# Head sums as matmuls with the products moving under a held sliding 0/1 mask

**Profiler page.** The page is one execution under the profiler, slowest core; times in us unless marked ns, Lnnn a source line. Parts: engine busy times, 40 slices in busy tenths (PEclk is TensorE's granted clock), DMA queues, the critical chain, the costliest instruction groups (busy, mean ns, idle before and its releaser), DMA issues.

```text
span 1426.2 us, 24362 instructions
## 1 busy us (share of the span) xinstructions
PE 1109.3 (78%) x5574; PEld 852.9 (60%) x5575; DVE 726.3 (51%) x1623; ACT 474.3 (33%) x1142; POOL 565.5 (40%) x602
## 2 busy tenths in 40 slices
PE   1965899899999989999998999957635311999980
PEld 0433678676767767677776767746423101888870
DVE  2667435556465546546556565776475630122215
ACT  0232114343344334344333434434222211333330
POOL 3000676454545445454554545670000464233330
PEclk9889657877778779787788778968675555999995
DMA  4112444332333233333333323320000144577758
GB/s 128 53 59 66 110 124 117 94 94 79 92 88 97 83 80 106 86 91 90 96 87 94 95 80 105 106 55 1 0 23 0 54 149 159 176 232 226 231 187 269
DMA packets 99891, 148.40 MB, mean 104 GB/s; under 512 B 18279, under 2 KB 73826, under 8 KB 99779
## 3 DMA queue, kind: packets, MB, share of 16 engines
q0 software_dynamic: 26400, 74.13, 18.2%
q1 hardware_dynamic: 67763, 71.53, 16.6%
q10 hardware_dynamic: 5616, 1.34, 0.4%
HBM read 121.67 MB, written 25.27 MB: 103 GB/s over the span
## 4 chain that ended last, share of the span: by engine, by line
PE 64%; DVE 15%; issue 7%; DMA 5%; DVEq 4%; ACT 2%; SPq 2%; POOL 1%; POOLq 0%; ACTq 0%
PE banks L982 22%; PE banks L969 10%; PE banks L956 10%; PE banks L1085 6%; PE banks L942 3%; PE banks L1107 3%; DVE arena L1311 2%; DMA expert_rows<-arena,big 2%; DVEq L1314 2%; DVE acc L1319 2%; DVE xs L1608 1%; DMA arena<-expert_rows 1%; PE banks L1046 1%; DMA arena<-in_edge_attr_dram 1%; DVE peak L1340 1%
## 5 line engine op out<-in xcount | busy, mean ns | idle before, releaser
L549 POOL DMA_INDIRECT arena<-node_tab,src_col x440 | 425.9, 968 | 510.6 <-PE banks L982 268.0
L982 PE MATMUL banks<-arena,hot 128*128 128x264 f32 x880 | 328.1, 537 | 75.0 <-DVE arena L1311 37.5
L982 PEld LDWEIGHTS banks<-arena,hot 128*128 128x128 f32 x880 | 217.1, 258 | 167.9 <-issue 122.8
L673 ACT ACTIVATE renc<-banks 128x512 f32<-128x512 f32 x220 | 119.7, 596 | 332.4 <-PE banks L942 332.4
L969 PEld LDWEIGHTS banks<-head_mask,renc 128*128 128x128 f32 x1760 | 226.0, 208 | 2.8 <-issue 0.2
L956 PE MATMUL banks<-hotT,big 128*128 128x256 bf16 x1320 | 211.4, 322 | 16.6 <-DVE hotT L1298 8.3
L969 PE MATMUL banks<-head_mask,renc 128*128 128x4 f32 x1760 | 222.9, 259 | 0.0
L956 PEld LDWEIGHTS banks<-hotT,big 128*128 x1320 | 152.3, 117 | 79.3 <-issue 37.1
L1304 DVE SCALAR_TENSOR_TENSOR renc<-renc,a_col,banks 128x512 f32<-128x512 f32 x220 | 156.0, 744 | 57.7 <-PE banks L956 46.4
L1319 DVE TENSOR_TENSOR acc<-acc,banks 128x264 f32 x220 | 93.9, 427 | 151.3 <-PE banks L982 115.9
L1311 DVE TENSOR_TENSOR arena<-arena 128x1024 f32<-128x1024 f32 x110 | 147.9, 1345 | 29.4 <-ACT arena L709 29.4
(11 more groups left out here) (275 smaller groups left out, 873.4 us busy)
## 6 DMA issues: line engine op xcount, KB each, us to landing
arena<-in_L_ffn_expert_w_dram SPq DMA_DIRECT2D x96, 256.0 KB, 3.1
drel_b<-drel_log SPq DMA_DIRECT2D x55, 256.0 KB
arena<-expert_rows SPq DMA_DIRECT2D x32, 264.0 KB, 3.8
arena<-node_tab,src_col POOLq DMA_INDIRECT x440
node_tab<-arena SPq DMA_DIRECT2D x25, 132.0 KB, 1.7
xs<-in_x_dram SPq DMA_DIRECT2D x1, 3072.0 KB
big<-y_rows SPq DMA_DIRECT2D x4, 768.0 KB, 9.3
arena<-y_rows SPq DMA_DIRECT2D x4, 768.0 KB, 10.2
```

What stands on the lines that cost most here:

```text
L549: pool.indirect_dma_start(out=ring[:, k % RING, j, :], out_offset=None, in_=node_tab[:, :], in_offset=bass.IndirectOffsetOnAxis(ap=src_col ...
L673: act.activation(renc[:, u % RB, a, :], bank[a], ACT.Relu).then_inc(s_relu, 1)
L982: t = mm(bank[6 + k][:, 0:CA], hot[:, u % 2, at:at + P], ring[:, 2 * u + k, j, :], start=j == 0, stop=j == 1)
```

**Starting point.**

- time, median of 3: 1433.69 us (1423.77 to 1450.51)
- profiled execution: 1428.02 us
- its span: 1426.2 us
- TensorE matmul busy: 1109.3 us, 78%
- TensorE weight load busy: 852.9 us, 60%
- VectorE busy: 726.3 us, 51%
- ScalarE busy: 474.3 us, 33%
- GpSimd busy: 565.5 us, 40%
- mean granted clock of TensorE: 0.776

**Task.**

```python
x, src, dst, edge_attr            # (3125, 256), 50000 edges, 3 edge features
H, D = 8, 32
h = (layernorm(x) @ W.T).reshape(n, H, D)
alpha = einsum('ehd,hd->eh', h[src], a_src) + einsum('ehd,hd->eh', h[dst], a_dst)
enc = relu(edge_attr @ edge_W.T + edge_b).reshape(-1, H, D)
alpha = alpha + sum(enc * h[dst], axis=-1)            # per edge, per head
alpha = where(alpha >= 0, alpha, 0.2 * alpha)
ex = exp(alpha - segment_max(alpha, dst)[dst])
attn = ex / maximum(segment_sum(ex, dst)[dst], 1e-10)
x = x + segment_sum(h[src] * attn[..., None], dst).reshape(n, H * D) + bias
# then, on layernorm(x): router (256 -> 128 -> 6), top 2 of 6 experts,
# each expert three layers of 256 x 256, weighted sum added to x
```

**Change tried.** The head sums used to hold the products as weights (128 channels x 128 edges) and move a mask of four columns, which leaves sums with edges on partitions. Now a mask of 128 columns is held, which is zero but for the eight columns of the block at hand (a slice of `by_head` that slides by eight with each block), and 256 edges of products are moved. The results of a batch's 16 blocks are accumulated in PSUM and form the transposed logits at once. The gathered source logits are copied by ScalarE (`collect`) and added by TensorE with the identity (`add_logits`), so the transpose `turn_logits` is gone; the leaky rectifier now comes after it, on VectorE (`leak`). The batch chain uses banks 4 and 5 alternately. To make room, three small tensors become bf16 and the router's first weights are loaded after the pair loop.

```diff
--- before.py
+++ after.py
@@ -45,7 +45,7 @@
 KE = NPROD * EF + NPROD
 NPAIR = NK // 2
 LAGP = PB + PB // 2
-NLINK = 11
+NLINK = 12
 RING = 2 * BS
 RB = 2
 RU = 4
...
@@ -244,7 +244,7 @@
         hot = sb("hot", [P, 2, 4 * P])
         resets = sb("resets", [P, SL + 1], BF16)
         reset_x = sb("reset_x", [P, EB + 1], BF16)
-        al = sb("al", [P, 2, P])
+        al = sb("al", [P, EB])
         so_far = sb("so_far", [P, 2 * P])
         peak = sb("peak", [P, 2 * P])
         erow = sb("erow", [1, 2, H, BS + 1])
@@ -255,9 +255,10 @@
         frow = sb("frow", [1, 2, H])
         carry_c = sb("carry_c", [P, 2])
         scale = sb("scale", [P, H])
-        cut = sb("cut", [1, NKP + 1])
-        cut_next = sb("cut_next", [1, NBAT, BS])
-        steps = sb("steps", [1, NBAT, 2, BS + 1])
+        by_head = sb("by_head", [P, 2, (2 * BS - 1) * H])
+        cut = sb("cut", [1, NKP + 1], BF16)
+        cut_next = sb("cut_next", [1, NBAT, BS], BF16)
+        steps = sb("steps", [1, NBAT, 2, BS + 1], BF16)
         at_first = sb("at_first", [P, NBAT])
         not_first = sb("not_first", [P, NBAT])
         ones = sb("ones", [P, P])
...
@@ -684,6 +684,11 @@
                 act.wait_ge(s_dist, pp + 1)
                 act.activation(lanes, lanes, ACT.Relu, bias=1.0, scale=-1.0).then_inc(s_oh, 1)
 
+            def collect(c, b, gathered):
+                act.wait_ge(s_g[b], gathered)
+                act.activation(peak[:, :].rearrange("p (j l h) -> p j l h", j=2, l=BS), logits_of(b).rearrange("p l j h -> p j l h"),
+                               ACT.Copy).then_inc(s_lg, 1)
+
             def boundaries(c):
                 if not first(c):
                     act.wait_ge(s_dif, c)
@@ -706,7 +711,7 @@
                 act.wait_ge(s_exT, c + 1)
                 act.sem_inc(s_gate_act, 1)
                 for j in range(2):
-                    a = act.activation(logits_of(b)[:, :, j, :], bank[5][:, (2 + j) * P:(3 + j) * P].rearrange("p (l h) -> p l h", l=BS), ACT.Copy)
+                    a = act.activation(logits_of(b)[:, :, j, :], bank[4 + b][:, (2 + j) * P:(3 + j) * P].rearrange("p (l h) -> p l h", l=BS), ACT.Copy)
                 a.then_inc(s_exc, 1)
 
             def step_pair(i, u):
@@ -718,6 +723,8 @@
                 if inside(p, PB, PB * (NBAT + 1)):
                     if u % PB == 0:
                         boundaries(c)
+                        whole = 2 * BS * 16 * (i + u // PB)
+                        collect(c, 1 - u // PB, whole - (NKP - NK) * 32 if isinstance(p, int) and p > NPAIR else whole)
                     if u % PB == 1:
                         expand(c)
                     if u % PB == 2:
...
 
             act.wait_ge(s_acc, NK)
             act.dma_start(flat(b3_all[:, :, :]), expert_b3.rearrange("e c -> (e c)").partition_broadcast(P)).then_inc(s_b3, 16)
-            act.wait_ge(s_wt2, 16 * (1 + 2 * NE + 4))
+            act.dma_start(rw1[:, :, :], router_w1.rearrange("(a p) f -> p a f", p=P)).then_inc(s_b3, 16)
+            act.wait_ge(s_wt2, 16 * (1 + 2 * NE + 3))
 
...
@@ -959,16 +967,22 @@
 
             def add_heads(p, u, c):
                 pe.wait_ge(s_prod, 2 * p + 2)
-                if u % PB == 0 and not (isinstance(p, int) and p < PB):
-                    pe.wait_ge(s_link, NLINK * c + 1)
+                if u % PB == 0 and not (isinstance(p, int) and p < 2 * PB):
+                    pe.wait_ge(s_exc, c)
                 pe.sem_inc(s_gate_pe, 1)
                 for k in range(2):
-                    for j in range(2):
-                        at = j * P + (u % PB * 2 + k) * H
-                        for a in range(2):
-                            t = mm(bank[4][:, at + 4 * a:at + 4 * a + 4], renc[:, u % RB, a, k * EB + j * P:k * EB + (j + 1) * P],
-                                   head_mask[:, a, 4 * a:4 * a + 4], start=True, stop=True)
+                    l = u % PB * 2 + k
+                    for a in range(2):
+                        t = mm(bank[4 + u // PB][:, 0:EB], by_head[:, a, (BS - 1 - l) * H:(2 * BS - 1 - l) * H],
+                               renc[:, u % RB, a, k * EB:(k + 1) * EB], start=l == 0 and a == 0, stop=False)
                 t.then_inc(s_red, 1)
+
+            def add_logits(c, b):
+                pe.wait_ge(s_lg, c + 1)
+                pe.sem_inc(s_gate_pe, 1)
+                for j in range(2):
+                    t = mm(bank[4 + b][:, j * P:(j + 1) * P], peak[:, j * P:(j + 1) * P], ident[:, :], start=False, stop=j == 1)
+                t.then_inc(s_alT, 1)
 
             def aggregate(pp, u):
                 pe.wait_ge(s_oh, pp + 1)
@@ -982,34 +996,25 @@
                         t = mm(bank[6 + k][:, 0:CA], hot[:, u % 2, at:at + P], ring[:, 2 * u + k, j, :], start=j == 0, stop=j == 1)
                     t.then_inc(s_agg, 1)
 
-            def turn_logits(c):
-                pe.wait_ge(s_al, c + 1)
-                if not first(c):
-                    pe.wait_ge(s_exc, c)
-                pe.sem_inc(s_gate_pe, 1)
-                for j in range(2):
-                    t = pe.transpose(bank[5][:, j * P:(j + 1) * P], al[:, j, :], ident[:, :])
-                t.then_inc(s_alT, 1)
-
-            def turn_ends(c):
+            def turn_ends(c, b):
                 pe.wait_ge(s_ends, c + 1)
                 pe.sem_inc(s_gate_pe, 1)
-                pe.transpose(bank[5][0:1, 2 * P:3 * P], so_far[:, 2 * P - 1:2 * P], ident[:, :])
-                pe.transpose(bank[5][0:1, 3 * P:4 * P], peak[:, 0:1], ident[:, :]).then_inc(s_erow, 1)
-
-            def turn_carry(c):
+                pe.transpose(bank[4 + b][0:1, 2 * P:3 * P], so_far[:, 2 * P - 1:2 * P], ident[:, :])
+                pe.transpose(bank[4 + b][0:1, 3 * P:4 * P], peak[:, 0:1], ident[:, :]).then_inc(s_erow, 1)
+
+            def turn_carry(c, b):
                 pe.wait_ge(s_crow, c + 1)
                 pe.wait_ge(s_f, c + 1)
                 pe.sem_inc(s_gate_pe, 1)
                 for r in range(2):
-                    pe.transpose(bank[5][:, 2 * P + r:2 * P + r + 1], crow[0:1, r, :], ident[0:1, 0:1])
-                mm(bank[5][:, 2 * P + H:2 * P + 2 * H], ones[0:1, :], frow[0:1, 1, :], start=True, stop=True).then_inc(s_ccol, 1)
-
-            def turn_back(c):
+                    pe.transpose(bank[4 + b][:, 2 * P + r:2 * P + r + 1], crow[0:1, r, :], ident[0:1, 0:1])
+                mm(bank[4 + b][:, 2 * P + H:2 * P + 2 * H], ones[0:1, :], frow[0:1, 1, :], start=True, stop=True).then_inc(s_ccol, 1)
+
+            def turn_back(c, b):
                 pe.wait_ge(s_ex, c + 1)
                 pe.sem_inc(s_gate_pe, 1)
                 for j in range(2):
-                    t = pe.transpose(bank[5][:, (2 + j) * P:(3 + j) * P], peak[:, j * P:(j + 1) * P], ident[:, :])
+                    t = pe.transpose(bank[4 + b][:, (2 + j) * P:(3 + j) * P], peak[:, j * P:(j + 1) * P], ident[:, :])
                 t.then_inc(s_exT, 1)
 
             def step_pair(i, u):
@@ -1022,8 +1027,16 @@
                     encode(p + 2, (u + 2) % (2 * PB), PB // 2 * i + (u + 2) // 4)
                 if inside(p, LAGP, NPAIR + LAGP):
                     aggregate(p - LAGP, (u - LAGP) % (2 * PB))
-                if inside(p, PB, PB * (NBAT + 1)) and u % PB < 4:
-                    (turn_logits, turn_ends, turn_carry, turn_back)[u % PB](c)
+                if inside(p, PB, PB * (NBAT + 1)):
+                    b = 1 - u // PB
+                    if u % PB == 0:
+                        add_logits(c, b)
+                    if u % PB == 1:
+                        turn_ends(c, b)
+                    if u % PB == 2:
+                        turn_carry(c, b)
+                    if u % PB == 3:
+                        turn_back(c, b)
             encode(0, 0, 0)
             look_up(0, 0, 0)
             encode(1, 1, 0)
...
@@ -1149,6 +1163,8 @@
                 for s in range(2):
                     t = link(dve.tensor_scalar(a_blk[:, ob, s, :], head_mask[:, ob, :], a_col[:, ob, s:s + 1], None, ALU.mult))
             dve.sem_inc(s_ablk, 1)
+            link(dve.memset(by_head[:, :, :], 0.0))
+            link(dve.tensor_copy(by_head[:, :, (BS - 1) * H:BS * H], head_mask[:, :, :]))
             link(dve.tensor_copy(we_bf[:, 0, :, :], we[:, :, :]))
             link(dve.tensor_tensor(we_res[:, :, :], we[:, :, :], we_bf[:, 0, :, :], ALU.subtract))
...
@@ -1326,28 +1342,24 @@
                 ins.then_inc(s_link, 1)
                 dve.wait_ge(s_link, NLINK * c + links[0])
 
-            def logits(c, b, reduced, gathered):
+            def leak(c, b):
                 links[0] = 0
-                dve.wait_ge(s_red, reduced)
-                dve.wait_ge(s_g[b], gathered)
-                chain(c, dve.tensor_tensor(al[:, :, :].rearrange("p j (l h) -> p j l h", l=BS),
-                                           bank[4][:, 0:2 * P].rearrange("p (j l h) -> p j l h", j=2, l=BS),
-                                           logits_of(b).rearrange("p l j h -> p j l h"), ALU.add))
```

(43 more changed lines are left out.)

**Forecast.** The pair loop was taken as bounded by TensorE's instruction stream: (4.1 + 1.9) / 0.95 = 6.3 us plus 0.85 idle gives 7.15 a pair, 0.5 less, about 58 us over 110 pairs: 1375 us, between 1305 and 1445.

**Effect.** The edit saved 8.8% of the run time.

| | before | changed |
|---|---|---|
| time, median | 1442.1 us (1423.77 to 1457.01, 4 runs) | 1302.88 us (1300.88 to 1306.84, 4 runs) |
| span of the profiled execution | 1426.2 us | 1299.1 us |
| mean granted clock over the span | 0.776 | 0.883 |
| TensorE matmul busy | 1109.3 us | 978.0 us |

The changed kernel takes 0.912 of the time of before (95% interval 0.905 to 0.919).

What follows compares the result with a forecast made beforehand.

Steps and rivals of the forecast that it cites:

- Nothing is saved in the instructions themselves: Pair loop's head sums: the new ones take 1.9 us a pair at full clock, no less than 1.85 before.
- The falls are caused by the four-column matmuls: Pair loop: 1.9 us of four-column matmuls lower TensorE's clock to a mean 0.78; 256 columns keep it nearly always full.
- The sum: Pair loop: 6.3 us of work at clock 0.95 plus about 0.85 us idle gives 7.15 us a pair, 0.5 less.
- The last step of the forecast: Pair loop: 0.5 us less a pair over 110 pairs saves about 58 us, giving 1375 us.
- The way to the other side: Pair loop: stalls lower the clock, which does not rise; head sums cost 2.9 us a pair, kernel 1530 us; slower: 0.16.
- The small terms: Freed wait at a batch's start, copy on ScalarE and later router load: under 5 us together.

**Why the prediction was right.**

The kernel was forecast at 1375 us, 1305 to 1445, and came to 1302.88 us, 0.912 of before (0.905 to 0.919). The direction and the mechanism were right. The gain was over twice what was named as likeliest, and the measured median lies 2 us below the lower end of the range.

**The main cause.** The clock that TensorE is granted in the pair loop rises from 0.78 to 0.99, because the head sums, over a quarter of TensorE's busy time in the loop, now move wide operands. A pair takes 6.47 us instead of 7.75, and 1.19 of the 1.28 us comes from matmuls that the change leaves as they were. That it is the width, three runs show. With the old structure kept and only the moving mask widened from four to 128 columns the kernel took 1303.13 us at a clock of 0.99, the same as the full change. With the new structure kept and the sums narrow again (and left out of the result) it took 1459.44 us at 0.76. And the kernel before with eight useless 256-column matmuls a pair added took 1323.28 us at 0.97, where without them it takes 1440 us in the median and 1413.94 at its fastest.

**"Nothing is saved in the instructions themselves": right.** The forecast set 1.9 us a pair at full clock for the new sums against 1.85 for the old. At full clock the sums of a pair take 1.89 us and took 1.85, though half as many instructions do the work. In the mean they went from 2.01 to 1.93 us a pair. The aggregation, which the change leaves alone, went from 2.91 to 2.05.

**"The falls are caused by the four-column matmuls": right for most of them.** When it was written, this was a reading of rows in which clock and width went together; the runs bear it out. TensorE is recorded as busy for 561 of 600 us before and 556 after, and for 557 of 600 with narrow sums in the new structure. At nearly one busy share the clock was 0.78, 0.99 and 0.76. Of the falls from 1.00 in slices of 2 us from 200 to 800 us, 24 of the 47 before had no idle time in their slice or the three ahead of it; after the change there are five falls, all behind a wait of 1.7 to 2.3 us, so most falls near idle time went too. The page "TensorE: Matmul & The Clock Gate" of the Trainium skill (Part 1: The HAM clock gate, "What's actually happening") says that activity releases the throttle; the trace agrees, with 0.99 where wide matmuls follow each other. The same part of the Trainium skill lets the clock depend on how busy the engine has been recently; here the busy time of the profile does not tell the two kernels apart, and the measurement decides: with four-column matmuls in over a quarter of the busy time the clock was 0.78.

**The sum: too small a gain, in two terms, both off the same way.** It took a mean clock of 0.95, which made (4.1 + 1.9) / 0.95 = 6.3 us of TensorE's work a pair; measured were 0.99 and 556.3 / 92.7 = 6.00 us, 0.3 less. It let idle time grow from 0.5 to 0.85 us, since the batch chain on VectorE was to weigh more beside a faster TensorE; it stayed at 0.47 us. TensorE's idle time ahead of the aggregation, nearly all of it a wait for VectorE, grew only from 30.8 / 77.4 = 0.40 to 41.8 / 92.7 = 0.45 us a pair. The chain had slack: VectorE in its turn waits for TensorE in it, and that wait became shorter (for the batch's logits from 5.2 us a batch, 52.2 in ten, to 3.5, 38.8 in eleven). Together 6.47 us a pair instead of 7.15 explains the gap of 72 us: 0.68 us over 110 pairs is 75. The last step of the forecast is slightly off as well: 0.5 us over 110 pairs is 55 us, not 58.

**The way to the other side (clock unchanged, sums at 2.9 us a pair, 1530 us) did not come.** It rested on stalls making the clock fall. The idle time a pair is nearly the same in both kernels (0.50 and 0.47 us), and the falls without idle time are gone. Stalls do account for the five that are left, so this way had a true part, but a small one: they leave the mean clock at 0.99. Its price stands in no row: 0.37 us for an instruction of 256 columns, where the 0.236 us measured at full clock gives 0.236 / 0.78 = 0.30. By that estimate the sums would cost 2.4 us a pair and the kernel some 1485 us; by its own 0.95 us a pair it would be 1538.

**The small terms.** The loop became 128.0 us shorter and the span 127.1, so whatever the mask's set-up and the later load of the router's weights cost, it is no more than about 1 us together, within the forecast's 5. The second bank, the copy on ScalarE and the missing transpose bring nothing measurable: without them, but with a wide mask, the time was 1303.13 us against 1302.88.

**What to carry to other kernels.**

Look at the granted clock of a stretch beside TensorE's busy share: a stretch that is busy almost throughout (93% here) at a clock well below 1.00 (0.78), while another of the same kernel has 1.00, may be losing its clock to matmuls with few moving columns, and the cost then shows in their wide neighbours. First see whether the clock falls behind idle time or without any. With 128x128 weights that change at every instruction, a wider moving operand cost little (at full clock 16 instructions took 1.85 us with four columns and 1.95 to 2.02 with 128), so widen it, or swap the operands, before restructuring anything around it. To learn whether this is the case, add useless wide matmuls between the narrow ones: if the kernel gets faster and its clock rises, it is the clock. Only 4, 128 and 256 columns were tried; how many are enough is not known from these runs.

**What the runs showed of the hardware that was not expected.**

- The clock fell in work without a gap: 24 of its 47 falls before (200 to 800 us) had no idle time in their slice of 2 us or the three ahead of it. In all, 161 of the 248 slices of 2 us in which TensorE was busy throughout show a clock below 1.00 before, and 10 of 238 after the change.
- Added work made a kernel faster: eight bf16 matmuls of 256 columns a pair, 880 in all, took the kernel before from 1440.38 to 1323.28 us.
- Between float32 matmuls of four columns with 128x128 weights, such a matmul costs 0.04 us (0.30 us for eight), and 0.12 us in a row of its own kind (12 in 1.47 us).
- The times scattered less where the clock stayed up. The kernel before ranged over 33 us in four runs (1423.77 to 1457.01) and 38 us in seven others, and the one with narrow sums in the new structure over 34 us in four. The changed kernel ranged over 6 us, the old one with the wide mask over 3 and the one with added matmuls over 11, in four runs each.
